# Message stage of a two-layer graph kernel: scaled rows formed in PSUM, straight code, and batch statistics computed beside the first gathers

### What does this kernel compute?

```python
agg = segment_sum(x[src], dst, N)                 # layer 0
t   = relu(batchnorm((1 + eps_gin) * x + agg) @ W1 + b1)   # batchnorm over the rows of (..) @ W1 + b1
u   = t @ W2 + b2 + x
h   = relu(batchnorm(u, g2, bt2))                 # mean and variance of u over all N rows
x1  = layernorm(x + h)
s   = x1 @ LW                                     # layer 1
out = layernorm(x1 + segment_sum(edge_weight * s[dst], src, N))
```

### Which lines change?

The two wide DVE passes on gathered rows write to a PSUM tile `yt` instead of back to `ru`: the first reads `ru` and a copy of `scale2` held in PSUM (`scale2p`, made by ScalarE), the second reads `yt` and `bias2`, and the third, which was rows and x from SBUF, reads `yt` and `rx`. The gathered rows get a ring of 6 instead of 4, freed by the first pass. The small copies of indices (`picked`) and the rings for counts and targets go: the gathers take their indices from `gdst`, the adds from a whole array `tsrc`. The loops of the message stage are written out for all 98 groups. GpSimd's order becomes six gathers, then adds of group g and gather of group g+6. The computation of the batch statistics moves, instruction for instruction, from the end of the product stage's block to the head of the message stage's block. Unchanged: the selection matrices, TensorE's work, ScalarE's order within a group, and the last sweep.

```diff
@@ product stage: taken out at its end, on PE, ACT, DVE and GpSimd
-                pe.wait_ge(s2, 1)
-                for j, t in enumerate((usum, qsum)):
-                    for g in range(G):
-                        last = nc.tensor.matmul(pt[j][:, 0:D], ones[:, :], t[:, g, :], start=(g == 0), stop=(g == G - 1))
-                last.then_inc(p2, 1)
...
-                act.wait_ge(s2, 6)
-                nc.scalar.activation(st2[:, 3, :], st2[:, 2, :], ACT.Sqrt).then_inc(p2, 1)
...
                 pool.wait_ge(u_summed, NB + 1)
-                pool.sem_inc(s2, 1)
@@ message stage
-        ru = [sb(f"ru{s}", [128, K, D], f32, ph) for s in range(ERING)]
+        ru = [sb(f"ru{s}", [128, K, D], f32, ph) for s in range(URING)]
...
+        scnt = sb("scnt", [128, C], f32, ph)
+        tsrc = sb("tsrc", [128, C], i32, ph)
...
+        scale2p = ps("scale2p", D, ph)
+        yt = ps("yt", K * D, ph)
@@ GpSimd
-                def gather(g, slot, use):
-                    pool.wait_ge(m_picked, g + 1)
+                def gather(g):
+                    after(pool, m_a, g - URING + 1)
                     pool.sem_inc(pool_passed, 1)
                     for k in range(K):
-                        pool.indirect_dma_start(ru[slot][:, k, :], None, ubuf,
-                                                IOA(ap=picked[slot][:, k:k + 1], axis=0)).then_inc(mu_gathered[slot], 16)
+                        c = g * K + k
+                        pool.indirect_dma_start(ru[g % URING][:, k, :], None, ubuf,
+                                                IOA(ap=gdst[:, c:c + 1], axis=0)).then_inc(mu_gathered[g % URING], 16)
...
-                def both(g, slot, use):
-                    gather(g + 2, *back(slot, use, -2))
-                    add(g - 4, slot, use - 1)
-
-                for g in range(6):
-                    gather(g, g % ERING, g // ERING)
-                over(pool, 4, NG - 2, ERING, both)
-                for g in range(NG - 6, NG):
-                    add(g, g % ERING, g // ERING)
+                for g in range(URING):
+                    gather(g)
+                for g in range(NG):
+                    add(g)
+                    if g + URING < NG:
+                        gather(g + URING)
@@ DVE: the statistics first, then the groups
+                dve.wait_ge(p2, 1)
+                mark(nc.vector.tensor_scalar(st2[:, 0, :], comb[0][:, 0:D], 1.0 / N, None, ALU.mult))
...
+                dve.wait_ge(scale2_moved, 1)
+                sc = scale2p[:, :].unsqueeze(1).to_broadcast([128, K, D])
                 bi = bias2[:, :].unsqueeze(1).to_broadcast([128, K, D])
+                yv = yt[:, :].rearrange("p (k d) -> p k d", k=K)
...
-                    dve.wait_ge(mu_gathered[slot], (use + 1) * (16 * K))
-                    nc.vector.tensor_tensor(ru[slot][:, :, :], ru[slot][:, :, :], sc, ALU.mult).then_inc(m_a, 1)
+                    dve.wait_ge(mu_gathered[us], (g // URING + 1) * (16 * K))
+                    nc.vector.tensor_tensor(yv, ru[us][:, :, :], sc, ALU.mult).then_inc(m_a, 1)
                     between()
                     between()
                     dve.wait_ge(m_a, g + 1)
-                    nc.vector.tensor_tensor(ru[slot][:, :, :], ru[slot][:, :, :], bi, ALU.add).then_inc(m_b, 1)
+                    nc.vector.tensor_tensor(yv, yv, bi, ALU.add).then_inc(m_b, 1)
                     between()
-                    if picks:
-                        pick(g + 3, (slot + 3) % ERING)
...
-                    nc.vector.scalar_tensor_tensor(out=rx[slot][:, :, :], in0=ru[slot][:, :, :], scalar=0.0, in1=rx[slot][:, :, :],
+                    nc.vector.scalar_tensor_tensor(out=rx[slot][:, :, :], in0=yv, scalar=0.0, in1=rx[slot][:, :, :],
                                                    op0=ALU.max, op1=ALU.add).then_inc(m_y, 1)
...
-                    if aims:
-                        aim(g - 2, *back(slot, use, 2))
+                    choose(g)
+                    if g:
+                        aim(g - 1)
...
-                over(dve, 2, NG - 3, ERING, lambda g, slot, use: group(g, slot, use, scales(g - 1)))
...
+                for g in range(NG):
+                    group(g, scales(g - 1) if g else [])
@@ ACT
+                act.wait_ge(s2, 11)
+                nc.scalar.copy(scale2p[:, :], scale2[:, :]).then_inc(scale2_moved, 1)
@@ PE, at the head of the block
+                for j, t in enumerate((usum, qsum)):
+                    for g in range(G):
+                        last = nc.tensor.matmul(comb[j][:, 0:D], ones[:, :], t[:, g, :], start=(g == 0), stop=(g == G - 1))
+                last.then_inc(p2, 1)
```

More of the change, by code:

```diff
@@ L20 @@
 EBUF = 6
+URING = 6
 KA = 4
@@ L578, in _ @@
                 last.then_inc(p1, 1)
+        usum = sb("usum", [128, G, D], f32)
+        qsum = sb("qsum", [128, G, D], f32)
         ph = ExitStack()
@@ L826, in _ @@
                 add_x(NB, NB % RING, NB % 2, TP, NB // 2)
[L829 to L852, removed]
             @block.gpsimd
@@ L895, in gnn @@
         ph = ExitStack()
+        st2 = sb("st2", [128, 4, D], f32, ph)
         rx = [sb(f"rx{s}", [128, K, D], f32, ph) for s in range(ERING)]
-        ru = [sb(f"ru{s}", [128, K, D], f32, ph) for s in range(ERING)]
+        ru = [sb(f"ru{s}", [128, K, D], f32, ph) for s in range(URING)]
         msg = [sb(f"msg{s}", [128, K, D], f32, ph) for s in range(ERING)]
@@ L910, in gnn @@
         comb = [ps(f"mcomb{s}", K * D, ph) for s in range(2)]
+        scale2p = ps("scale2p", D, ph)
+        yt = ps("yt", K * D, ph)
         mx_loaded = [sem(f"mx_loaded{s}") for s in range(ERING)]
-        mu_gathered = [sem(f"mu_gathered{s}") for s in range(ERING)]
-        m_picked = sem("m_picked")
+        mu_gathered = [sem(f"mu_gathered{s}") for s in range(URING)]
+        scale2_moved = sem("scale2_moved")
         m_spread = sem("m_spread")
@@ L933, in gnn, with rows_of, load_u, load_x @@
         m_added = sem("m_added")
+        def rows_of(b):
+            return TE if b == NE else 128
+        def load_u(eng, b, n):
+            P = rows_of(b)
+            eng.dma_start(un[n % EBUF][0:P].rearrange("p g d -> p (g d)"), block_of(uve, b, P)).then_inc(un_loaded[n % EBUF], 16)
+        def load_x(eng, b, n):
+            P = rows_of(b)
+            eng.dma_start(xn[n % EBUF][0:P].rearrange("p g d -> p (g d)"), block_of(xve, b, P)).then_inc(xn_loaded[n % EBUF], 16)
+        def loaded(n):
+            return (n // EBUF + 1) * 16
         with ph, nc.Block() as block:
@@ L937, in _, with load, add @@
             def _(sp):
-                def load(g, slot, use):
+                def load(g):
                     after(sp, m_msg, g - ERING + 1)
[L940 to L951, removed]
+                    sp.dma_start(rx[g % ERING][:, :, :].rearrange("p k d -> p (k d)"),
+                                 xdst[bass.ds(g, 1)].rearrange("a p r -> (a p) r")).then_inc(mx_loaded[g % ERING], 16)
+                first = NG - 6 * EBUF
+                for g in range(NG):
+                    load(g)
+                    if g >= first and (g - first) % 6 == 0:
+                        load_u(sp, (g - first) // 6, (g - first) // 6)
+                        load_x(sp, (g - first) // 6, (g - first) // 6)
             @block.gpsimd
             def _(pool):
-                def gather(g, slot, use):
-                    pool.wait_ge(m_picked, g + 1)
+                def gather(g):
+                    after(pool, m_a, g - URING + 1)
                     pool.sem_inc(pool_passed, 1)
                     for k in range(K):
-                        pool.indirect_dma_start(ru[slot][:, k, :], None, ubuf,
-                                                IOA(ap=picked[slot][:, k:k + 1], axis=0)).then_inc(mu_gathered[slot], 16)
-                def add(g, slot, use):
+                        c = g * K + k
+                        pool.indirect_dma_start(ru[g % URING][:, k, :], None, ubuf,
+                                                IOA(ap=gdst[:, c:c + 1], axis=0)).then_inc(mu_gathered[g % URING], 16)
+                def add(g):
                     pool.wait_ge(m_sums, g + 1)
@@ L983, in _, with mark @@
             def _(dve):
-                sc = scale2[:, :].unsqueeze(1).to_broadcast([128, K, D])
+                n = [0]
+                def mark(ins):
+                    n[0] += 1
+                    ins.then_inc(s2, 1)
+                    dve.wait_ge(s2, n[0])
+                dve.wait_ge(p2, 1)
+                mark(nc.vector.tensor_scalar(st2[:, 0, :], comb[0][:, 0:D], 1.0 / N, None, ALU.mult))
+                mark(nc.vector.tensor_scalar(st2[:, 1, :], comb[1][:, 0:D], 1.0 / N, None, ALU.mult))
+                mark(nc.vector.tensor_tensor(st2[:, 2, :], st2[:, 0, :], st2[:, 0, :], ALU.mult))
+                mark(nc.vector.tensor_tensor(st2[:, 2, :], st2[:, 1, :], st2[:, 2, :], ALU.subtract))
+                mark(nc.vector.tensor_scalar(st2[:, 2, :], st2[:, 2, :], 0.0, EPS, ALU.max, ALU.add))
```

(160 more changed lines are left out.)

10 lines of the change are left out of this document (2 added, 8 removed).

### Where does the old version spend its time?

How to read it: one execution, slowest core, us unless ns; L and a number is a source line. 1 busy time by engine, 2 the same in 40 slices (tenths; PEclk the granted TensorE clock), 3 DMA queues, 4 the chain that set the end, 5 groups by cost and what they waited for, 6 DMA issues and landing times. The chain is left out here.

```text
span 5392.4 us, 86631 instructions
## 1 busy us (share of the span) xinstructions
PE 4017.2 (74%) x26830; PEld 2983.3 (55%) x26830; DVE 3813.5 (71%) x6389; ACT 3023.6 (56%) x5247; POOL 2561.7 (48%) x1586
## 2 busy tenths in 40 slices
PE   8133327887999999999999999976776555555553
PEld 6122224444677777777777777755665454555553
DVE  4111108998677777777777777766665489999998
ACT  1000003443566666666666666644443389999999
POOL 7167770000566666666666666658877600000000
PEclk9666669999999999999999999988778767677776
DMA  9955559997455555555555555545566579999997
GB/s 397 426 131 86 85 75 368 410 410 303 172 210 210 210 208 208 208 208 208 208 209 209 209 208 208 207 172 114 116 127 153 114 307 395 396 394 395 396 394 270
DMA packets 342604, 1312.22 MB, mean 243 GB/s; under 512 B 46066, under 2 KB 98034, under 8 KB 267194
## 3 DMA queue, kind: packets, MB, share of 16 engines
q1 hardware_dynamic: 198358, 873.99, 42.6%
q0 software_dynamic: 98752, 230.92, 18.1%
q10 hardware_dynamic: 45428, 206.53, 9.4%
HBM read 821.77 MB, written 489.49 MB: 243 GB/s over the span
## 5 line engine op out<-in xcount | busy, mean ns | idle before, releaser
L792 DVE TENSOR_TENSOR tl<-tf,th 128x512 f16<-128x512 f32 (+1 forms) x784 | 1054.9, 1401 | 266.7 <-ACT th L745 266.7
L863 POOL TENSOR_TENSOR usum<-usum,ub 128x1024 f32<-128x1024 f32 x196 | 643.9, 3285 | 667.8 <-DVE ub L805 667.7
L705 PE MATMUL pc<-w2h,th 128*128 128x256 f16 x3136 | 855.4, 273 | 1.4 <-DVE ub L805 1.4
L707 PE MATMUL pc<-w2h,tl 128*128 128x256 f16 x3136 | 855.4, 273 | 0.0
L706 PE MATMUL pc<-w2l,th 128*128 128x256 f16 x3136 | 855.3, 273 | 0.0
L757 ACT ACTIVATE sq<-ub 128x1024 f32<-128x1024 f32 x196 | 207.2, 1057 | 779.0 <-DVE ub L805 779.0
L1265 PE MATMUL wr<-ident,wt 128*128 128x128 f32 x1568 | 317.6, 369 | 437.8 <-ACT wt L1289 437.8
L742 ACT ACTIVATE tf<-pt,bias,scale 128x512 f32<-128x512 f32 (+1 forms) x784 | 612.1, 781 | 9.5 <-PE pt L695 9.5
L745 ACT ACTIVATE th<-pt,bias,scale 128x512 f16<-128x512 f32 (+1 forms) x784 | 616.1, 786 | 0.0
L396 PE MATMUL comb<-rows_x,sel 128*128 128x256 f32 x980 | 269.9, 440 | 456.1 <-DMA rows_x<-in_x,gsrc 300.3
L866 POOL TENSOR_TENSOR qsum<-qsum,sq 128x1024 f32<-128x1024 f32 x196 | 548.9, 2800 | 0.0
(11 more groups left out here) (181 smaller groups left out, 9732.8 us busy)
## 6 DMA issues: line engine op xcount, KB each, us to landing
agg<-zrows SPq DMA_DIRECT2D x198, 1024.0 KB, 9.7
xb<-in_x SPq DMA_DIRECT2D x195, 512.0 KB, 9.5
ab<-agg SPq DMA_DIRECT2D x195, 512.0 KB, 8.8
xc<-in_x SPq DMA_DIRECT2D x195, 512.0 KB, 4.6
ac<-agg SPq DMA_DIRECT2D x195, 512.0 KB, 5.6
ubuf<-ub ACTq DMA_DIRECT2D x195, 512.0 KB, 4.7
un<-ubuf SPq DMA_DIRECT2D x97, 1024.0 KB, 9.1
xn<-in_x SPq DMA_DIRECT2D x97, 1024.0 KB, 7.3
```

What stands on the lines that cost most here:

```text
L705: nc.tensor.matmul(o, th[s][:, k, c], w2h[:, k, :], start=(k == 0), stop=False)
L707: last = nc.tensor.matmul(o, tl[s][:, k, c], w2h[:, k, :], start=False, stop=(k == KH - 1))
L792: nc.vector.tensor_tensor(tl[s][:, m, 0:n], tf[:, m, 0:n], th[s][:, m, 0:n], ALU.subtract).then_inc(tl_ready, 1)
L863: nc.gpsimd.tensor_tensor(usum[0:P], usum[0:P], ub[s][0:P], ALU.add).then_inc(usum_done, 1)
```

### What were the times without the change?

| | |
|---|---|
| median of 3 runs | 5395.79 us |
| the profiled execution's own time | 5394.05 us |
| its span | 5392.4 us |
| busy share of the span: PE, DVE, ACT, POOL | 74%, 71%, 56%, 48% |
| mean granted clock | 0.861 |

### What happened to the run time?

The kernel needs nearly the same time, 0.24% less.

The changed kernel takes 5382.28 us (median of 10 runs, 5378.44 to 5388.04) against 5395.79 us (10 runs, 5390.29 to 5397.94): a ratio of 0.9976 with a 95% interval of 0.9967 to 0.9986, or 13.5 us less. The direction came as forecast, and the time lies in the range, but 34 us were forecast.

A forecast was written before the change was run, and what follows sets the result against it. GpSimd was taken to set the message stage's pace, with each group's adds waiting for the previous group's to land. 5396 less 27 us (groups) and 7 us (start) gave about 5362 us, range 5338 to 5383 us.

The forecast's parts named there:

- GpSimd and DVE meet: Message stage: wide DVE passes on two SBUF operands slow GpSimd; one operand in PSUM gives 0.29 us less per group.
- how much of it survives: Message stage: adds waiting for the previous group's landing limit the gain to 0.25 to 0.3 us per group, about 27 us.
- the sign of the start: Message stage's start: gathers beside the statistics bring the first add about 5 us earlier, 7 us gained in all.
- The strongest case for slower: Message stage: fetching straight code adds 0.1 us before each GpSimd instruction, 39 us, PSUM relieves nothing: near 5430 us; slower 0.05.

### Why was the prediction right in its direction and wrong in its size?

**The main cause.** The kernel became 13.5 us faster (5395.79 to 5382.28 us) because DVE's wide passes (128x512 elements, over the gathered rows) now have one operand in PSUM and no longer lengthen GpSimd's indirect DMA instructions: an add went from 1.646 to 1.610 us, a gather from 1.128 to 0.999 us. With only those passes put back on SBUF operands (which frees the gathered rows later, but no gather waited for that) the kernel took 5399.49 us, the same as before within its interval. Everything else in the change, the written-out loops, the dropped copies of indices and the moved statistics, nets to about nothing. The two steps of the prediction that failed are how much of the shorter instructions is kept, and what moving the statistics does to the start.

**Right: GpSimd and DVE meet.** The prediction said that the wide passes with two SBUF operands slow GpSimd, and that with one in PSUM a gather falls from 1.128 to about 1.02 us and an add from 1.646 to about 1.61. Measured: 0.999 and 1.610. Before, one such overlap in time looks like this (start us, length us; GpSimd's second add and the two gathers, then DVE's third pass):

```profile
3806.74 1.60 POOL L968 DMA_INDIRECT agg<-msums,mtarget  x1 [0.30 <-ACT msums L1120]
3808.64 1.45 POOL L959 DMA_INDIRECT ru<-ubuf,picked  x1 [0.30 <-issue]
3810.40 0.98 POOL L959 DMA_INDIRECT ru<-ubuf,picked  x1 [0.30 <-issue]
```

```profile
3808.52 0.69 DVE L1059 SCALAR_TENSOR_TENSOR rx<-ru,rx 128x512 f32<-128x512 f32 x1
```

The gather starts 0.12 us into the pass and takes 1.45 us. After the change a gather also starts inside that pass, and takes its plain 1.02 us:

```profile
3816.70 1.02 POOL L933 DMA_INDIRECT ru<-ubuf,gdst  x1 [0.30 <-issue]
```

```profile
3816.43 0.68 DVE L1055 SCALAR_TENSOR_TENSOR rx<-yt,rx 128x512 f32<-128x512 f32 x1
```

Between 3660 and 4060 us, the 28 gathers before that ran beside a wide pass for 0.5 to 0.7 us took 1.49 us on average, the 36 that met none 0.98 us; after, the 26 that ran beside one for 0.5 to 0.7 us took 1.02 us. The passes themselves did not change (0.68 to 0.70 us for 128x512 in either place). The Trainium skill, page SBUF — State Buffer, section "SBUF: two separate sides", states that a DVE instruction with two SBUF inputs and a GpSimd instruction that reads SBUF exclude each other from a port pair that they share: whichever starts first keeps it for its whole length, and the other waits. The lengthened gathers, which take their indices from an SBUF tile, agree with that. The reverse does not show here: beside adds that had started first, as the one at 3806.74 us, the passes took 0.69 us as ever.

**Wrong: how much of it survives.** The prediction saw that the adds of a group wait for the landing of those before, and sized that chain at 6.55 us a group, from a distance of 6.43 us seen in the drain, the end of the stage when no gathers are left, against 6.8 us then. The mechanism was right, and the size was off. The 6.43 was the shortest of the last five distances in the drain, which ran up to 6.6 us. In the full stage the changed kernel settled at 6.68 us in the median: 1.62 + 0.30 + 1.60 us for the two adds and 3.15 us from the end of the second until the next group's adds start. The gain per group was 0.15 us in the median (6.83 to 6.68), not 0.25 to 0.3, and 12.5 us over the stage, not 27. GpSimd's instructions had shortened by 0.33 us per group, and the wait took back more than half.

With odd groups adding to a second table, so that a group waits for the adds of two groups before (their messages are then missing from the output), the groups came every 6.43 us, GpSimd's own time, and the kernel took 5327.03 us, 55 us less. Of that about 25 us came from the pace, about 22 us from six longer waits for landing, and 12 us from the drain. With the wide passes back on SBUF operands the two-table kernel took 5351.74 us: where that wait paces nothing, the passes through PSUM are worth 24.7 us, against 17.2 us with one table (5399.49 and 5382.28 us).

**Wrong: the sign of the start.** The prediction took the statistics for time that the first gather waits for, 16.2 us, and expected 7 us from letting the gathers run beside them. It did not ask what else held the block. Seven stores of 1 MB of zeros were landing until about 3594.4 us, and the statistics, 3582.0 to 3596.6 us, ran beside them almost for free: only their last 2.2 us held the gathers back by themselves. Moved behind the end of the block, they start when the stores have landed: the block opened 16.4 us after the start of GpSimd's last sum (by TensorE's first instruction) where it had been 17.5 us (by DVE's first), so only 1.1 us was won there, and 14.6 us of statistics came after it. DVE's first wide pass came 31.0 us after that sum's start, not 23.5 us, and the first add 5.9 us later than before. The three instructions of DVE that show it are the first pass before, then the last step of the statistics and the first pass after:

```profile
3603.09 0.69 DVE L1042 TENSOR_TENSOR ru<-ru,scale 128x512 f32<-128x512 f32 x1 [5.63 <-DMA ru<-ubuf,picked]
```

```profile
3604.83 0.35 DVE L978 COPY cols<-pturn 128x2 f32<-128x2 f32 x2 [1.28 <-PE pturn L1140]
3605.22 0.70 DVE L1040 TENSOR_TENSOR yt<-ru,scale2p 128x512 f32<-128x512 f32 x1
```

With the statistics alone put back into the product stage's block the kernel took 5376.65 us, 5.6 us less than with the whole change, and its first add came 45.8 us after the last sum's start, not 50.4. With the stores sent early instead, it took 5379.1 us, and the first add came 46.05 us after that start: sooner than with the whole change, but still 1.5 us later than in the kernel before. So the stores are a part of the loss and not all of it: 7.7 us between the last sum's end and the next block stayed, with the DMA engines empty, and the statistics came behind them. What the 7.7 us are was not found.

**Not forecast:** the way from the last add to the last sweep became 3.0 us shorter. It is so in the traces of all the kernels with the straight code, but no run isolated it. The strongest case for slower, that straight code would slow GpSimd's issue, did not occur: the gap stayed 0.30 us.

The sum of what was won, forecast and measured in the two profiled executions: groups 27 and 12.5 us, start 7 and -5.9 us, end 0 and 3.0 us, together 34 and 9.6 us. The medians differ by 13.5 us, and the stages ahead vary by some microseconds from trace to trace.

### What carries over to other kernels?

When one cost on an engine is relieved, look for the wait that runs in its shadow and take its length from the stage's steady state, not from the drain's best case: it decides how much of the relief is kept. Before work is moved out of a block, ask what else the block's end waits for, the stores in flight above all: here the work beside them was almost free, and behind them it cost 5.9 us. Wide DVE passes with both inputs in SBUF lengthened GpSimd's gathers (1.49 against 0.98 us), and one operand in PSUM cost DVE nothing here (0.68 to 0.70 us a pass either way).

### What did the runs show of the hardware?

An indirect gather of 128 rows that starts in a DVE pass on two SBUF operands took 0.43 us longer than one in such a pass with an operand in PSUM (1.45 against 1.02 us); the rest of that pass was 0.57 us. Two adding indirect DMAs took about 3.15 us from the end of the second instruction until the next group's adds could start, in the drain, with no gathers beside them (3.0 to 3.2 us), as in the full stage, so that the dependent adds, 256 rows a group, came once in 6.4 to 6.7 us, and in 9.9 to 12.2 us six times. Going over from the product stage's block to the message stage's left 7.7 us empty with the stores sent early, where GpSimd's sum was the last instruction, and 0.5 us in the kernel before, where DVE's was.
